# Adding a masked output bias on VectorE, and normalising one group of nodes instead of two inside a wide layer

**Profile.** The page is one execution under the profiler, slowest core; times in us unless marked ns, Lnnn a source line. Parts: engine busy times, 40 slices in busy tenths (PEclk is TensorE's granted clock), DMA queues, the critical chain, the costliest instruction groups (busy, mean ns, idle before and its releaser), DMA issues.

```text
span 2504.1 us, 31694 instructions
## 1 busy us (share of the span) xinstructions
PE 2319.7 (93%) x11584; PEld 1303.9 (52%) x11616; DVE 1762.7 (70%) x3726; ACT 1397.1 (56%) x1610; POOL 846.2 (34%) x665
## 2 busy tenths in 40 slices
PE   6899997999989998899988999889998899988998
PEld 5158451584516745167442674427744277442763
DVE  1889538894498944889358893588836988369884
ACT  6567165671666716667166661666626665266750
POOL 1802328023270233702337023460234503255032
PEclk9999999999999999999999999999999999999999
DMA  8500274002740027400373003730037201372000
GB/s 306 185 1 1 76 243 169 1 1 76 259 153 1 1 84 263 141 1 1 108 254 126 1 4 125 258 103 1 30 117 254 89 1 51 110 260 68 1 1 9
DMA packets 70332, 246.08 MB, mean 98 GB/s; under 512 B 40614, under 2 KB 41508, under 8 KB 41508
## 3 DMA queue, kind: packets, MB, share of 16 engines
q1 hardware_dynamic: 70180, 244.08, 28.5%
HBM read 239.86 MB, written 4.19 MB: 97 GB/s over the span
## 4 chain that ended last, share of the span: by engine, by line
PE 74%; DVE 20%; ACT 3%; issue 2%; DMA 1%; POOL 0%; DVEq 0%; POOLq 0%
PE ps L389 28%; DVE work L833 11%; PE ps L401 9%; PE ps L403 9%; PE ps L402 9%; PE ps L381 8%; DVE work L821 5%; PE ps L415 3%; PE ps L505 2%; ACT adjT L619 2%; PE ps L488 1%; PE ps L425 1%; PE ps L492 1%; DMA rows<-in_adj 1%; PE ps L552 1%
## 5 line engine op out<-in xcount | busy, mean ns | idle before, releaser
L931 DVE TENSOR_TENSOR adj_lo<-adjT,adj_hi 128x1024 fp32r<-128x1024 f32 x512 | 638.8, 1280 | 67.9 <-PE ps L403 42.4
L677 ACT ACTIVATE adj_hi<-adjT 128x1024 fp32r<-128x1024 f32 x512 | 540.7, 1059 | 200.2 <-PE ps L403 198.1
L401 PE MATMUL ps<-adj_hi,msg_hi 128*128 128x512 f32 x1024 | 412.4, 403 | 11.7 <-DVE adj_lo L931 9.6
L1045 POOL TENSOR_TENSOR rstd<-var,neghalf 128x4 f32<-128x4 f32 (+1 forms) x136 | 147.1, 1082 | 773.4 <-DVE var L795 685.9
L403 PE MATMUL ps<-adj_hi,msg_lo 128*128 128x512 f32 x1024 | 400.0, 391 | 0.0
L402 PE MATMUL ps<-adj_lo,msg_hi 128*128 128x512 f32 x1024 | 399.3, 390 | 0.0
L638 ACT ACTIVATE ps<-ps 128x1024 f32<-128x1024 f32 x256 | 257.5, 1008 | 200.2 <-PE ps L441 199.7
L1058 POOL TENSOR_TENSOR work<-rows,adjT 128x1024 f32<-128x1024 f32 x128 | 302.3, 2362 | 68.3 <-DMA rows<-in_adj 51.3
L833 DVE SCALAR_TENSOR_TENSOR work<-ps,work 128x1024 f32<-128x1024 f32 x256 | 303.9, 1222 | 26.6 <-ACT ps L638 14.4
L619 ACT ACTIVATE adjT<-ps 128x1024 f32<-128x1024 f32 x256 | 248.6, 1021 | 120.5 <-PE ps L381 120.0
L651 ACT ACTIVATE work<-ps 128x512 f32<-128x512 f32 x96 | 57.2, 595 | 430.4 <-PE ps L389 367.6
(11 more groups left out here) (96 smaller groups left out, 2366.1 us busy)
## 6 DMA issues: line engine op xcount, KB each, us to landing
rows<-in_adj SPq DMA_DIRECT2D x224, 1024.0 KB, 4.9
xa<-in_x SPq DMA_DIRECT2D x32, 128.0 KB, 2.5
out_x<-xb SPq DMA_DIRECT2D x32, 128.0 KB, 5.4
adjT<-in_L_gnn_U SPq DMA_DIRECT2D x1, 128.0 KB, 2.8
w<-in_L_gnn_W SPq DMA_DIRECT2D x2, 64.0 KB
b1b<-in_L_gnn_b SPq DMA_DIRECT2D x1, 64.0 KB
b2b<-in_L_gnn_b SPq DMA_DIRECT2D x1, 64.0 KB
mask<-in_nodemask SPq DMA_DIRECT2D x1, 64.0 KB
```

The source lines that it names most:

```text
L401: pe.matmul(ps[:, g, :], msg_hi[:, k, :], adj_hi[:, h, o, :], start=(k == 0), stop=False)
L677: act.activation(adj_hi[:, n % HI_SLOTS, :, :], piece(n), ACT.Copy).then_inc(hi_ready, 1)
L931: dve.tensor_sub(adj_lo[:, n % LO_SLOTS, :, :], piece(n), adj_hi[:, n % HI_SLOTS, :, :].bitcast(fp32)).then_inc(lo_ready, 1)
```

**Starting point.**

- time, median of 3 runs: 2501.48 us (2500.66 to 2511.15)
- profiled execution, its own time: 2506.04 us
- span of that execution: 2504.1 us, 31694 instructions
- granted TensorE clock: 0.982
- PE (matmul) busy: 2319.7 us, 93%
- DVE (VectorE) busy: 1762.7 us, 70%
- ACT (ScalarE) busy: 1397.1 us, 56%
- POOL (GpSimd) busy: 846.2 us, 34%
- chain that ended last: PE 74%, DVE 20%, ACT 3%, issue 2%, DMA 1%

**Computes.**

```python
def _gcn_layer(h, adj, W, b):
    msg = h @ W + b
    return relu(einsum('bij,bjd->bid', adj, msg))

def L1(x, adj, node_mask):
    h = _gcn_layer(x, adj, W0, b0)      # 64 -> 128 features
    h = _gcn_layer(h, adj, W1, b1)      # "wide": 128 -> 128
    h = _gcn_layer(h, adj, W2, b2)      # "wide": 128 -> 128
    return (h @ Wout + bout) * node_mask

x = layernorm(x + L0(x, adj, ...))
x = layernorm(x + L1(x, adj, nodemask[..., None]))
x = layernorm(x + L2(x, adj, ...))
x = layernorm(x + L3(x, adj, ...))
```

**Patch.** GpSimd's two products and sums per group (`x1m`) go, with their two semaphores. VectorE adds `bout` to the result out of PSUM, and then multiplies by the mask and adds `xa` with four narrow operations per group, one for each block of 128 nodes. In the second wide layer only group 0 is summed (tile 21), given its variance (tile 22) and normalised (tile 25). Groups 1, 2 and 3 follow behind the layer's last subtraction.

```diff
-    OUT_AFTER, SUM_AFTER, VAR_AFTER, NORM_AFTER = (18, 20), (21, 25), (22, 26), (24, 28)
+    OUT_AFTER, SUM_AFTER, VAR_AFTER, NORM_AFTER = (18, 20), 21, 22, 25
...
                     last.then_inc(x1_whole, 1)
+                dve.wait_ge(x1_whole, (b + 1) * NG)
...
-                        if layer == 1 and n in SUM_AFTER:
-                            sum_L1(b, SUM_AFTER.index(n), result, seen, grp)
-                        if layer == 1 and n in VAR_AFTER:
-                            variance(yv_L1[VAR_AFTER.index(n)])
-                        if layer == 1 and n in NORM_AFTER:
-                            normalise(b, X_L1, NORM_AFTER.index(n), xa, yv_L1)
-                post_L1(b, 2, result, seen, grp)
-                post_L1(b, 3, result, seen, grp)
+                        if layer == 1 and n == SUM_AFTER:
+                            sum_L1(b, 0, result, seen)
+                        if layer == 1 and n == VAR_AFTER:
+                            variance(yv_L1[0])
+                        if layer == 1 and n == NORM_AFTER:
+                            normalise(b, X_L1, 0, xa, yv_L1)
+                for g in range(1, NG):
+                    sum_L1(b, g, result, seen)
+                    layer_norm(b, X_L1, g, xa, yv_L1)
...
-            def sum_L1(b, g, result, seen, grp):
-                mask_b = ...
+            def sum_L1(b, g, result, seen):
                 r = result(X_L1, g, 4 + g % 2)
-                dve.tensor_mul(yv_L1[g % 2], r, over(grp(mask_b, g))).then_inc(post_read, 1)
+                dve.tensor_add(yv_L1[g % 2], r, boutb[:, :].unsqueeze(1).to_broadcast([P, G, C]))\
+                    .then_inc(post_read, 1)
                 seen(X_L1, g)
-                dve.wait_ge(x1m_ready, b * NG + (g + 1))
-                link(dve.tensor_add(yv_L1[g % 2], yv_L1[g % 2], x1m[:, g * G:(g + 1) * G, :]))
+                for c in range(G):
+                    t = g * G + c
+                    last = dve.scalar_tensor_tensor(yv_L1[g % 2][:, c, :], yv_L1[g % 2][:, c, :], mask[:, b, t:t + 1],
+                                                    xa[:, t, :], ALU.mult, ALU.add)
+                link(last)
...
-                pool.wait_ge(msg_ready, b * 2 * NG + 2 * NG)
-                pool.wait_ge(x1_whole, (b + 1) * NG)
-                for g in range(NG):
-                    pool.tensor_mul(grp(x1m, g), boutb[:, :].unsqueeze(1).to_broadcast([P, G, C]),
-                                    grp(mask_b, g).unsqueeze(2).to_broadcast([P, G, C])).then_inc(bout_masked, 1)
-                    pool.wait_ge(bout_masked, b * NG + (g + 1))
-                    pool.tensor_add(grp(x1m, g), grp(x1m, g), grp(xa, g)).then_inc(x1m_ready, 1)
                 for g in range(2):
                     norm(X_L1, g)
```

More of the change, by code:

```diff
@@ L145, in adjacency_stack_kernel @@
                  for i in range(2)]
-        x1m = xb
         x2b = work[:, 0, 0:T * C].rearrange("p (t c) -> p t c", c=C)
@@ L209, in adjacency_stack_kernel @@
         dinv_set = sem("dinv_set")
-        bout_masked = sem("bout_masked")
-        x1m_ready = sem("x1m_ready")
         x2b_ready = sem("x2b_ready")
@@ L1008, in batch @@
                     layer_norm(b, X_L3, g, xb)
-            def sum_L1(b, g, result, seen, grp):
-                mask_b = mask[:, b, :] if isinstance(b, int) else \
-                    mask[:, bass.ds(b, 1), :].rearrange("p a t -> p (a t)")
+            def sum_L1(b, g, result, seen):
                 r = result(X_L1, g, 4 + g % 2)
-                dve.tensor_mul(yv_L1[g % 2], r, over(grp(mask_b, g))).then_inc(post_read, 1)
+                dve.tensor_add(yv_L1[g % 2], r, boutb[:, :].unsqueeze(1).to_broadcast([P, G, C]))\
+                    .then_inc(post_read, 1)
                 seen(X_L1, g)
-                dve.wait_ge(x1m_ready, b * NG + (g + 1))
-                link(dve.tensor_add(yv_L1[g % 2], yv_L1[g % 2], x1m[:, g * G:(g + 1) * G, :]))
-            def post_L1(b, g, result, seen, grp):
-                sum_L1(b, g, result, seen, grp)
-                layer_norm(b, X_L1, g, xa, yv_L1)
+                for c in range(G):
[3 more added lines that the diff above has]
+                link(last)
             def sum_L3(b, g, result, seen, grp):
```

**Outcome.** The edit saved 1.2% of the run time.

The changed kernel takes 2475.6 us (median of 6 runs, 2474.38 to 2477.15), against 2504.89 us for the kernel before in the same comparison. The ratio is 0.9882, with a 95% interval of 0.9867 to 0.9897.

A forecast was written before the change was run, and what follows sets the result against it. TensorE was taken to bound the kernel, losing time to VectorE's adj_lo. Losses of 2.2 us for each of 8 graphs, 18 us, would vanish and 7 us of new waiting come: net 11 us, 2490 us, range 2479 to 2499.

The forecast's parts named there:

- the stretch that was read: Second wide layer, beside GpSimd's products: 59 matmuls fill 14.2 us, a claimed loss of about 0.8 us.
- the second stretch: Later in that layer, two groups normalised between the subtractions: 39 matmuls fill 10.1 us, about 1.4 us claimed lost.
- The chain of three groups: Behind the layer, VectorE normalises three groups in turn: 4.9, 5.2 and 5.7 us, ending 13.3 us behind its last matmul.
- the point at which TensorE wants it: About 12.4 us behind the layer's last matmul, five sevenths through the 12.24 us stretch of 56 matmuls.
- The strongest way to the other side: Losses in the layer stay, new wait 1 us for each graph, about 2509 us; no chance of its own given.

**Why the prediction was wrong: the mechanism held, its losses were sized too small, and a clock that falls less often was left out.**

The main cause: in the second wide layer TensorE's matmuls no longer wait for adj_lo, the small half of the adjacency that VectorE makes, since GpSimd's products no longer slow VectorE there and the second group of nodes (group 1) is normalised behind the layer. From the last message matmuls to the third group of output matmuls a graph took 42.94 us before and 39.51 us after. That is 27.4 of the 30.6 us between the two profiled spans (2504.1 and 2473.5 us; medians 2504.89 and 2475.6 us).

- *GpSimd's products and the second group of nodes normalised inside the layer both make adj_lo late and cost time; taking away both gives all of it back.* Held. With GpSimd's products put back as unused work, the layer's stretch took 1.49 us more for each graph, and the kernel 2491.6 us. With group 1 put back inside the layer, and no products, the stretch took 2.42 us more, the stretch behind it 0.41 us less in seven graphs and 0.76 in the last, and the kernel took 2494.3 us. Neither alone is the cause, and the move of group 1 is the greater part. The two add up to 3.91 us, 0.48 more than the 3.43 us that the change gave back. Some 0.45 us of that is a group's longer sum, which the kernel before did not have: there the second group cost 1.97 us and the products 1.46.
- *The losses are 0.8 us a graph by the products and 1.4 by the second group, 18 us in all.* This step failed: they were 1.46 and 1.97 us, 3.43 us a graph, 27.4 us in all. The prediction counted matmul records in a stretch, multiplied by 0.23 us, and took the rest of the stretch for the loss. The counts hold records that only reach over the edge of the stretch (0.39 us long, one every 0.23 us), so the loss came out too small, and one of the six late tiles of the products lay outside the stretch that was read. (For the second stretch even these counts give 1.1 us, 10.1 less 39 times 0.23, and not 1.4.) Starts in the timeline show the loss in full: beside the products a tile took 1.55 or 1.68 us instead of 1.37.
- *Three groups behind the layer make TensorE wait 0.9 us a graph.* The wait exists, but it is 0.41 us (0.76 in the last graph), 3.6 us in all instead of 7. The chain of three groups took 15.4 us, not 15.8: in the fourth graph from 1171.94 to 1187.38 us, with the last matmul of the layer at 1174.4 us. The four narrow operations of a group took 0.87 us together, not four times 0.276, and so added 0.45 us to a group instead of 0.6. The chain ended only just behind the point at which TensorE wants it.
- *The rest of a graph stays as it was.* This was assumed without a word, and it failed. Ahead of a graph's first narrow product TensorE idles 2.4 us; in the profiled execution before the change the granted clock then fell to its lower level (1.2 GHz) in all eight graphs, in the one after it in four. The product's 104 matmuls take about 24.2 us with the fall and 22.5 us without, so 5.7 us of the gain come from there. Filling that idle time with eight unused matmuls brought 22.54 us in every graph of either kernel, and left 2469.5 against 2492.9 us: 23.3 us are the change's own. The Trainium skill (TensorE: Matmul & The Clock Gate, section "What's actually happening") says that a gate sets the array's clock to half or to full by how busy TensorE has been; the 0.51 behind the idle time agrees. That an equal idle time, in another graph, leaves the clock at 1.00 was seen, and its cause stays open: graphs of another length came with another pattern, but no run was made to tell why.
- *The strongest way to the other side: the losses in the layer stay because of the one remaining group.* Refuted: between the last message matmuls and the third output matmuls no tile waits for adj_lo any more.

In sum: 11 us were forecast. The layer gave 9.4 us more, the wait behind it took 3.4 us less, and the clock gave 5.7 us; together 29.5 us, against 29.3 us between the medians. The forecast time of 2490 us was reckoned from 2501.48 us, the median of the first three runs of the kernel before; its median beside the changed kernel was 3.4 us more.

**What to carry to other kernels.**

Where an engine is fed by one that is nearly as busy, measure the loss by starts in the timeline against the tile's pitch without waits (1.37 us here), not by waits or by counts in a stretch: the waits for adj_lo on the profile's page were 9.6 us, and the late tiles that the change did away with gave 27.4 us. Small operations on the feeding engine cost in full once its lead is used up (0.45 us more in the second group's sum came back as 0.45 us of the layer). Behind the stretch they can cost far less, as with the second group of nodes here, 19.4 us inside and 3.6 us behind, so move them there until the next stage just begins to wait. Before putting a gain down to a change, see whether a clock fall elsewhere comes as often as before, and fill the idle time ahead of it in both kernels to compare them without it.

**What the runs showed of the hardware.**

- VectorE's subtraction of two SBUF operands took 1224 ns without GpSimd's products and 1631 ns beside them, and 1629 ns when they were put back as unused work. Those products and sums, of 128x256 elements, took 1.60 us each, where an addition of that size beside an idle VectorE took 0.73 us. The Trainium skill (SBUF — State Buffer, section "Who interferes with whom") says that a VectorE instruction with two SBUF inputs contends with a GpSimd instruction that reads SBUF, and the trace agrees. The same section calls the port pair that the two share an exclusive lock. Taken one after the other a subtraction and an addition would need 1.22 + 0.73 = 1.95 us, an estimate from their times alone (1.83 us from the distance of their starts alone, 1.14 and 0.69 us); the trace has a pair every 1.6 us, so here they overlap in part, and the lock does not hold for the whole of each.
- A late tile costs more than the gap ahead of its first matmul: the second one starts 0.31 us behind the first instead of 0.23.
- After 2.4 us without matmuls TensorE ran the next 3.5 us at 0.51 of its clock in the first graph, fell to that level for a time in others, and stayed at 1.00 in others still. Eight matmuls in that gap kept it at 1.00 in all 16 graphs of two kernels.
